# Two step orders of a fused encoder, attention and expert kernel rearranged

### What is the reference?

```python
def layer(h, p):                                   # encoder, 4 layers, 12 heads of 16
    q, k, v = heads(h @ wq + bq_), heads(h @ wk + bk_), heads(h @ wv + bv_)
    attn = softmax(einsum('bhqd,bhkd->bhqk', q, k) / sqrt(dk), axis=-1)
    o = einsum('bhqk,bhkd->bhqd', attn, v)
    h = _ln(h + o @ wo + bo_, g1_, bn1_)
    ff = relu(h @ w1 + b1_) @ w2 + b2_
    return _ln(h + ff, g2_, bn2_)
...
h = concatenate([tok(x), txt(x_txt)], axis=1)      # 49 + 512 tokens per batch
h = h + attn(layernorm(h))                         # 12 heads of 64, diagonal masked
h = h + ffn(layernorm(h))                          # 8 experts, top 2
```

### Which lines change?

Only the two strings change; every engine does the same instructions on the same shapes in another order, and the buffer of each ring job and the counts waited for follow from the order.

```diff
-ORDER = "jeehemehememhmepemhemheepheejmeppmememefmepmmfefmjmpjemmfmffefmepemfemfmmpmfmfjjfp"
+ORDER = "hjmemehememehmepmehemheejeepphmejempemjefeepemfmefmfepmfmfmefmmpmmfmmfemfemffjmpjp"
-A_ORDER = "qqvqqvwmeswmmsswmswmrsvqvvmermsmsrrsprreeeeeeemesmrrpsemmrsmpsmsprsmresmmmsrrspspeerermemlsprssqqqpxrrpeemresmmrrpsseerleeeememsspeperremrsmsmrpmrrsspreeerermmrmsspemsrsmqrsqrpremesrmrmmsmprsrsmrrrspsrqqsprrqqxppeeeemsmmsprrmsmssmprserepreermrmsmrrpsmrsprseeeerrrreeeememrprssreemmsmsprrrsrperreeepemmssmpsmmpsrrrrpprrpsrsrpxrr"
+A_ORDER = "qqqqvwmmsswmmsswmmssvqmswemsmsveermesvemmssvermmsmsspeereerrmmmsspsrmsmrrsrqspqqxrrppreeeepeemsmmrprsmmrrslsprrrspeerreereeeeeremmssmpmmsmsrppsmsremrsrrrpsmmrsmsrpsrprleerrreeeeeemmmrspmssqqprspsqqqqxpprereemremsrrsprrerememsrspreeerrerrerermmmpsspmrmrssrmpssmmrssrprmmsmrprsspreemesmsperererrrpreereeerremsmmprrpppsrspsxrrrprr"
```

### Where does the old version spend its time?

One profiled execution on the slowest core, in us unless ns is written; L12 is line 12 of the kernel. 1 busy time (PEld: TensorE's weight loads), 2 busy tenths in 40 slices (PEclk: granted clock), 3 DMA queues, 4 the chain that ended last, 5 costly groups with the idle time before them and its releaser, 6 DMA issues. The chain is left out here.

```text
span 3870.4 us, 56739 instructions
## 1 busy us (share of the span) xinstructions
PE 3522.7 (91%) x21536; PEld 2441.4 (63%) x21536; DVE 2421.2 (63%) x4986; ACT 2118.1 (55%) x3283; POOL 1129.3 (29%) x1040
## 2 busy tenths in 40 slices
PE   4899999999999999999999659999999999939998
PEld 3355555555555555555555457887887887729998
DVE  6566665666666666666665265767767767734444
ACT  1545454545555455555554248778778778714333
POOL 6223232323233323332332221121221122134444
PEclk8899999999999999999999869999999999969999
DMA  7332433333343424342432731121111111116663
GB/s 184 94 117 84 119 92 102 99 107 105 90 110 94 119 81 118 92 121 79 115 89 65 231 79 27 35 52 27 48 47 33 43 47 40 32 67 169 172 172 96
DMA packets 240272, 357.28 MB, mean 92 GB/s; under 512 B 43600, under 2 KB 138352, under 8 KB 235904
## 3 DMA queue, kind: packets, MB, share of 16 engines
q1 hardware_dynamic: 216000, 289.50, 26.7%
q0 software_dynamic: 23232, 63.36, 6.2%
q10 hardware_dynamic: 768, 0.79, 0.1%
HBM read 230.97 MB, written 107.36 MB: 87 GB/s over the span
## 5 line engine op out<-in xcount | busy, mean ns | idle before, releaser
L650 DVE TENSOR_REDUCE mx<-ring 128x2 f32<-128x1024 f32 x768 | 920.5, 1222 | 448.5 <-PE ring L407 441.8
L537 ACT ACTIVATE probs<-ring 128x1024 f32<-128x1024 f32 x768 | 766.7, 1024 | 440.1 <-PE ring L420 434.1
L1777 DVE CUSTOM_DVE_ANT_0 a_ring<-a_ring,a_masks 128x561 f32<-128x561 f32 (+1 forms) x480 | 351.7, 755 | 189.3 <-PE a_ring L1427 186.5
L407 PE MATMUL ring<-k_stack,q_stack 48*128 48x512 f32 x1536 | 366.5, 482 | 69.1 <-DVE mx L650 45.2
L420 PE MATMUL ring<-q_stack,k_stack 64*128 64x512 f32 x1536 | 352.3, 477 | 61.5 <-DVE mx L650 39.3
L1482 ACT ACTIVATE a_ring<-a_ring,a_nmx 128x561 f32<-128x561 f32 (+1 forms) x480 | 333.9, 696 | 133.7 <-DVE a_nmx L1777 128.8
L434 PE MATMUL acc<-probs,vals 128*32 128x512 f32 x3072 | 376.2, 608 | 0.6 <-ACT probs L537 0.6
L1307 POOL TENSOR_SCALAR_AFFINE_SELECT a_probs<-a_probs 128x256 f32<-128x256 f32 (+1 forms) x240 | 95.5, 398 | 919.5 <-ACT a_probs L1520 919.5
L407 PEld LDWEIGHTS ring<-k_stack,q_stack 48*128 48x128 f32 x1536 | 146.2, 191 | 286.3 <-DVE mx L650 103.5
L1520 ACT ACTIVATE a_probs<-a_ring 128x561 f32<-128x561 f32 (+1 forms) x480 | 274.0, 636 | 96.2 <-PE a_ring L1427 94.0
L420 PEld LDWEIGHTS ring<-q_stack,k_stack 64*128 64x128 f32 x1536 | 142.1, 189 | 282.7 <-issue 87.4
(11 more groups left out here) (250 smaller groups left out, 7057.1 us busy)
## 6 DMA issues: line engine op xcount, KB each, us to landing
q_stack<-qk_scratch SPq DMA_DIRECT2D x576, 64.0 KB, 2.4
k_stack<-qk_scratch SPq DMA_DIRECT2D x576, 64.0 KB, 2.4
qk_scratch<-qk_hi SPq DMA_DIRECT2D x32, 768.0 KB, 3.6
qk_scratch<-qk_lo SPq DMA_DIRECT2D x32, 768.0 KB, 5.2
a_q_hm<-a_q_hl SPq DMA_DIRECT2D x48, 280.5 KB
a_k_hh<-a_k_hh SPq DMA_DIRECT2D x48, 280.5 KB
tokens<-h_out SPq DMA_DIRECT2D x33, 384.0 KB, 2.9
h_in<-tokens SPq DMA_DIRECT2D x32, 384.0 KB, 4.0
```

Of the source, the lines that this page charges most:

```text
L407: last = nc.tensor.matmul(buf[:, r, :], q_st[s][terms, t, P * i:P * i + P], k_st[s][terms, t, :], start=True, stop=True)
L537: nc.scalar.activation(probs[n % 2][:, pair:pair + 2, x // 2, :], buf[:, :, :], ACT.Exp, scale=DK ** -0.5).then_inc(act, 1)
L650: nc.vector.tensor_reduce(mx[s][:, i, :].rearrange("p (r t) -> p r t", r=2)[:, :, t], buf[:, :, :], AX, ALU.max).then_inc(dve, 1)
L1777: nc.vector.tensor_tensor_reduce(own, own, masks[0:r, 4 * P - P * i:4 * P - P * i + N], -1.0, LARGEST, ALU.add, ALU.min, nmx[0:r, i, h:h + ...
```

### How fast was the old version?

| what | value |
|---|---|
| time, median of 3 | 3879.96 us (3867.5 to 3884.82) |
| profiled execution, time / span | 3872.15 us / 3870.4 us |
| PE busy over the span | 3522.7 us (91%) |
| encoder, 1000 to 1500 us: PE / DVE / ACT busy | 468.06 / 324.47 / 264.16 us |
| attention, 2500 to 3000 us: PE / DVE / ACT busy | 496.97 / 361.61 / 383.29 us |
| one encoder max reduction on DVE, mean of 768 | 1222 ns |
| one encoder exponential on ACT, mean of 768 | 1024 ns |
| encoder, 300 to 1900 us: exponential matmuls seen, of 1536 in all | 1176 |
| in that stretch, PE waiting at the transposes after attention on ACT's hT copy | 10.0 us |
| granted PE clock, 1000 to 1500 us and 2500 to 3000 us | 0.99 and 1.00 |

### Did it help?

Change in run time: -3.4%.

The changed kernel takes 3744.92 us (median of 4 runs, 3741.01 to 3746.66) against 3878.11 us for the kernel before (median of 4 too; the table ahead has three of these runs); the ratio is 0.9658, with a 95% interval of 0.9634 to 0.9681. The profiled execution went from 3870.4 to 3742.0 us of span, 128.4 us less.

A forecast was written before the change was run, and what follows sets the result against it. PE was taken to bound both changed phases, with ring-buffer waits in the encoder. Encoder waiting 22, attention value-product runs 6, encoder runs 6, less 5 for new attention waits: 29 us less, 3851 us, range 3808 to 3892 us.

The forecast's parts named there:

- what bounds the phases: PE bounds attention (busy 497 of 500 us) and encoder (468 of 500 us, the rest waiting for a ring buffer).
- the direction: Whole kernel: chances 0.56 for faster by over 0.5%, 0.27 for within 0.5%, 0.17 for slower by over 0.5%.
- the middle: Middle of the encoder half: about 2 us of the 2.4 us a half of waiting for DVE's max reductions goes.
- the term for the head: Start of the encoder half: 1.3 us more waiting on DVE; 3.5 us instead would give about 3921 us.
- the runs of value products: Attention: about 0.19 us of PE a run; four runs fewer in each of 8 batches give 6 us.
- 5 us of new waiting: Attention: new waits from nine exponentials in a row may take back some 5 us.
- the encoder's one run of F32 steps fewer: Encoder: one run of value products fewer in each half, at 0.19 us if it costs the same, 6 us.
- 0.7 us a half of waiting: Encoder: net gain of about 2 us in mid-half less 1.3 us at its start, times 32: 22 us.

### Why was the prediction wrong?

**The main cause.** The encoder order took 118 us in the traces (122 us when run alone, ratio 0.9687, 0.9652 to 0.9721), and it did so by removing waits of PE for ring buffers, the three PSUM buffers that its jobs share. An undisturbed half fell from 64.97 to 61.37 us. Its unhindered time, the sum over PE's steps of the shortest time to the next step's start that such a pair of steps shows in any trace, fell by 0.16 us only (give or take some tenths, by how the steps are paired); the time beyond it fell from 8.12 to 4.68 us. Over the 28 halves of the steady part that is 28 x 3.60 = 101 us. Halves disturbed in the old order, above all four in which PE's granted clock fell to half (68.1 us each), are worth 15 us more; the first halves of the phase cost 7 us, its end gives 9. The attention order gave 10.8 us.

**Right: what bounds the phases, and the direction.** I said that waiting for ring buffers behind DVE and ACT was what the encoder could lose, and that the new middle of the half would remove most of it. From the transposes ahead of the output projection to the first step of the next half's head, the middle and the closing (the last steps of a half, with the layer norm), it went from 57.07 to 54.00 us, and the five waits of 0.34 to 0.92 us in the old middle are gone. A kernel with that middle between the old head and a closing like the old lost those five as well, although it made two new ones of 1.07 and 1.16 us; it took 3841.1 us (0.991, 0.9887 to 0.9932). The direction came right although the term for the head had the wrong sign.

**Mis-sized: the middle.** I put the recorded waits for the max reductions, 2.4 us a half, at 2 us gained; 3.1 us were. I also explained them by six or seven score jobs in a row. The old middle has one such run, of six; 1.38 of its 3.37 us of waits lie there, the other 1.99 us elsewhere. The record is a lower bound: a job that followed 1.25 us after its neighbour, at a pace of 0.23 to 0.34, was listed with 0.85 us of waiting, since the matmul in front counts as busy until its modelled end. I had also counted only the waits that ended with DVE's maxima. The Trainium skill, in "TensorE: Matmul & The Clock Gate", section "Single matmul latency", has the latency of a single bf16 matmul as (398 + N) / 2.4 ns at full clock, by which 512 columns would take an estimated 379 ns. The profile here has 0.39 us at a spacing of 0.23 us for F32R matmuls of 512 columns; that agrees, but as the profile's matmul ends are modelled, it is no test.

**Wrong: the head.** I charged 1.3 us a half of new waiting to the head, the part up to the transposes ahead of the output projection, where the transposes after attention would meet the layer norm and the value copy on DVE. The head went from 7.90 to 7.36 us instead, with nine score jobs in both. The time lost in it to waits, by the sum above, hardly moved (1.88 and 1.83 us). I had judged the head as if it stood behind the old closing. In the new closing PE has the last value product ahead of those transposes as well as the value projection, so that 4.9 us lie between DVE's first step on the last feed-forward product and their start (1014.48 to 1019.36 us), where the old closing leaves 2.4 (1044.54 to 1046.94 us). DVE is through with the layer norm 0.4 us after they start and with the value copy 0.9 us later, and their reader begins 1.16 us after they start. With the new head on the old closing the reader begins 2.78 us after, PE waits 1.60 us, and that kernel took 3967.4 us (1.0234, 1.0197 to 1.0271). In its one half that has no layer norm ahead of the head, the stretch from the input transposes to those ahead of the output projection was as short as in the changed kernel, 6.72 against 6.71 us. So the effect I forecast exists, and the change's own closing avoids it.

**Missed: the clock.** I gave the granted clock no term. In the old loop it fell to half in four places, each about 3.1 us, and in the new loop nowhere. The other runs bear this out: over 15 runs of the kernel before, the time went from 3901.43 us at a mean granted clock of 0.951 to 3864.47 us at 0.966, the changed kernel's own clock, and that is still 119.6 us above the changed kernel; so the clock is worth some 14 us of the 133. In the kernel with the new head on the old closing PE, after waiting 1.60 us, ran at half clock for some 10 us in all in most halves. Its halves of 68.5 to 69.7 us stand against 66.6 us with little of that and 64.97 us in the old order, so the clock made more of its loss than the wait itself. The Trainium skill says in "TensorE: Matmul & The Clock Gate", Part 1, that "the default state is throttled, and activity releases the throttle"; the rows of that kernel agree, where a wait ends at 1050.67 us and the granted clock from 1052 to 1062 us is 0.54. Which waits bring one stays open: the kernel with one projection step moved waited more than the old one (a half of 65.96 us) and had no fall in its loop.

**Mis-sized: the runs of value products.** I put a run at 0.19 us of PE, from the two gaps around it, and set 5 us of new waiting against it. A run costs 0.35 us, because its first product also takes 0.16 us longer than each further one; 32 runs fewer make 11.2 us, against 10.8 us measured, and of the 5 us of new waiting 1 us shows (PE idle 84.4 us before, 85.4 us after). That the encoder's one run of F32 steps fewer gives 0.19 us a half, 6 us in all, neither the traces nor a run can tell: PE's unhindered time fell by 0.16 us, which is within what the pairing of the steps shifts. The Trainium skill's "TensorEngine Tiling (Array Packing)", section "Key Properties", says that changing the tiling mode drains TensorE; the products here use 64-column tiles and their neighbours the whole array, and the cost per run agrees with that, though the number format changes at the same place and no run separates the two.

**What the sum missed.** Forecast 29 us less, measured 133. In the encoder 0.7 us a half of waiting was forecast, apart from the 0.19 us for a run of F32 steps, and 3.6 us came: 1.8 us of the difference is the head, 1.1 us the middle, together 2.9 x 28 = 81 us; the clock and other disturbed halves add 15 us and the attention about 10. These make 106 us where 104 were missed; the 6 us forecast for the encoder's F32 steps, the start and the end of its phase, and the profiled execution, which is 128 us faster and not 133, make up the rest.

**What the length of the max reduction explains.** Halving the columns of that reduction (1.22 to 0.69 us) took 1.3 us from a half of the old order and 0.2 us from one of the new, so it is one reader among several: waits for DVE's second step on a projection (its copy `qk_lo`, up to 0.7 us), ACT's exponentials and ACT's copy of the input transposes (0.4 us each) came in its place. The two orders then still lay 2.46 us apart. One thing that the new order changes is how much PE time stands between a job and the next user of its buffer. Worked out from the two strings and the PE times of the steps, with jobs taking buffers as they come free and a job of several parts, such as a feed-forward step, holding its buffer until its last part, 12 of the 63 ring jobs of the old half are followed by the next user of their buffer after less than 0.7 us of PE work (two score jobs), among them three max jobs, five exponentials and a projection; in the new half 8 are, two of them max jobs, three exponentials, no projection. Moving one projection so that two of them stood in such places, against one, cost 1.0 us a half. But the count is not the whole cause: that order has 12 such jobs as well, and one of the old middle's largest waits came where the buffer's first user was a max job with an exponential job, a value product and another max job after it, some 2.6 us of PE work:

```profile
1037.94 0.50 PE L407 MATMUL ring<-k_stack,q_stack 48*128 48x512 f32 x2
1041.80 0.50 PE L407 MATMUL ring<-k_stack,q_stack 48*128 48x512 f32 x2 [0.76 <-DVE mx L650]
1039.10 0.69 DVE L623 TENSOR_TENSOR h1T_lo<-ring,h1T_hi 128x512 fp32r<-128x512 f32 x1 [1.60 <-ACT h1T_hi L540]
1040.52 3.49 DVE L650 TENSOR_REDUCE mx<-ring 128x2 f32<-128x1024 f32 x3
```

The max job at 1037.94 us stood behind the feed-forward transposes, whose copy ACT finishes first and DVE then subtracts, so its reduction began only at 1040.52 us. What DVE has queued ahead of a reduction counts beside the reduction's own length. How the 3.1 us of the middle divide between more PE time and a shorter queue is not shown.

### What carries over to other kernels?

In a ring of buffers, price an order by the PE time between each job and the next user of its buffer against the time its readers take, chains of two engines included; a long step that needs a buffer itself can wait for one and hold one (moving a projection into a run of score jobs cost 1.0 us a half), which a value product does not. Judge the start of a loop body together with the end of the body before it, because what the in-order reader still has queued decides how long the first buffers are held. Read lost time as start-to-start spacing beyond the pace of the same steps elsewhere, as recorded waits are only its lower part, and look for falls of the granted clock behind them.

### What did the runs show of the hardware?

In the kernel with the new head on the old closing, a wait of up to 1.60 us at the same place of each half was followed, in most halves, by 7 to 10 us at the lower of PE's two clock levels, 1.2 GHz (granted clock 0.54 from 1052 to 1062 us); the six transposes after attention, 0.80 us to the next start in the changed kernel at full clock, took 1.47 us then. A single value product in 64-column tiles between score products in the whole array costs 0.35 us of PE beyond the 0.94 us that each further one of a run takes.
